# Last phase of a routed expert layer: full tiles first, half tiles last, a third PSUM bank, and an earlier tile table

## What was changed

The last phase takes its nine tiles of 512 slots first and its eight of 256 slots after them, and the index tables are laid out accordingly. From tile 3 on, the first layer's products of a tile rotate over three PSUM banks, and the gelu output over four buffers instead of two; the transposes of a tile's results move two blocks later on TensorE. The second tile table is worked out before the last chunk's statistics, and the pieces of the last routing move to earlier places between tiles; the last chunk's rows are written one tile later on ScalarE. The logits of the last chunk stand ahead of the transposes and products of tile 0.

```diff
-    parts = [SQ] * begins[-1] + [FQ_MAX] + [FQ_MAX, HALF // P] * E
+    parts = [SQ] * begins[-1] + [FQ_MAX] * fulls + [HALF // P] * E
...
+        def hidden_bank(n):
+            return bank[3 + n % 2] if n < 3 * HB else (bank[3], bank[4], bank[7])[n % 3]
+        def bank_free(n):
+            return max((m + 1 for m in range(max(n - 3, 0), n) if hidden_bank(m) is hidden_bank(n)), default=0)
...
-                        wait(act, sm["hbl_ready"], HB * g + (b - 1))
-                        act.activation(h32[:, b % 2, 0:P * parts[g]], H_PS[b % 2][:, 0:P * parts[g]], ACT.Gelu,
+                        wait(act, sm["hbl_ready"], HB * (g - 1) + (b + 1))
+                        act.activation(h32[:, b, 0:P * parts[g]], hidden_bank(HB * g + b)[:, 0:P * parts[g]], ACT.Gelu,
...
             def last_softmax():
-                rows_of(NCH - 1)
                 softmax_exp(NG - 1)
...
-            walk(act, MT, step, {1: last_softmax, **{g + 1: sent_back(i) for g, i in freed.items()}})
+            walk(act, MT, step, {1: last_softmax, 2: lambda: rows_of(NCH - 1), **{g + 1: sent_back(i) for g, i in freed.items()}})
...
                     if c == NCH - 1:
                         first_expert()
+                        tile_counts(1)
...
-                if c == NCH - 1:
-                    tile_counts(1)
...
-            x_low(0, 0)
+            tile_tables(1)
+            dve.wait_ge(sm["route_ready"], 2)
             stats(NCH - 1)
             aggregate(NCH - 1)
             logits(NCH - 1)
+            x_low(0, 0)
             meta(0, 0)
+            route_choice(NG - 1, 0)
...
-            pieces = {(0, 0): lambda: route_choice(NG - 1, 0), (0, 1): lambda: route_choice(NG - 1, 1), (0, 2): last_exponents,
-                      (0, 3): lambda: route_hits(NG - 1), (1, 1): last_slots, (1, 3): next_tiles,
-                      (2, 1): unit_counts, (2, 3): unit_origins,
+            pieces = {(0, 0): lambda: route_choice(NG - 1, 1), (0, 1): lambda: route_hits(NG - 1), (0, 2): last_exponents,
+                      (1, 0): last_slots, (1, 2): lambda: route_weights(NG - 1), (2, 0): unit_counts, (2, 2): unit_origins,
                       (3, 1): full_tables, (4, 1): last_tiles}
...
-                wait(pe, sm["gelu_b"], HB * g + (b - 1))
+                m = HB * g + b
+                wait(pe, sm["gelu_b"], bank_free(m))
...
-                if g == 1:
-                    pe.wait_ge(sm["lg_sb"], NCH)
-                    ranks(NG - 1)
...
                     for b in range(HB):
+                        if b == 2 and prev:
+                            y_transposed(g - 1, 1 - k)
+                        if b == 3 and g == 0:
+                            pe.wait_ge(sm["lg_sb"], NCH)
+                            ranks(NG - 1)
...
-            xt(0, 0)
             r_transposed(NCH - 1)
+            logits(NCH - 1)
+            xt(0, 0)
             pe.wait_ge(w1_loaded[0], 16)
             pe.wait_ge(sm["xb_lo"], 1)
             hidden(0, 0, 0)
-            logits(NCH - 1)
             hidden(0, 0, 1)
```

More of the change, by code:

```diff
@@ L88, in build @@
     MEARLY = max(b - a for a, b in zip(begins[:-1], ends))
-    assert fulls == E + 1
-    parts = [SQ] * begins[-1] + [FQ_MAX] + [FQ_MAX, HALF // P] * E
+    parts = [SQ] * begins[-1] + [FQ_MAX] * fulls + [HALF // P] * E
     col = [sum(parts[:g]) for g in range(MT + 1)]
@@ L497, in _ @@
                 unit = (1, FULL)[k]
-                pool.iota(jfull[:, k, 0:2], [[unit, 2]], base=0, channel_multiplier=0, allow_small_or_imprecise_dtypes=True)
-                pool.iota(jfull[:, k, 3::2], [[unit, E - 1]], base=2 * unit, channel_multiplier=0, allow_small_or_imprecise_dtypes=True)
-                pool.iota(jfull[:, k, 2::2], [[unit, E // 2], [(0, HALF)[k], 2]], base=fulls * unit, channel_multiplier=0, allow_small_or_imprecise_dtypes=True)
+                pool.iota(jfull[:, k, 0:fulls], [[unit, fulls]], base=0, channel_multiplier=0, allow_small_or_imprecise_dtypes=True)
+                pool.iota(jfull[:, k, fulls:LAST], [[unit, E // 2], [(0, HALF)[k], 2]], base=fulls * unit, channel_multiplier=0, allow_small_or_imprecise_dtypes=True)
                 pool.iota(origin[:, k, :], [[CAP, E + 1]], base=0, channel_multiplier=0, allow_small_or_imprecise_dtypes=True)
@@ L547, in _ @@
             for g in range(NG - 1):
-                at = (4, 4, 5)[g]
+                at = (4, 4, 3)[g]
                 dispatch(g, 0, at)
@@ L684, in step @@
                             wait(act, sm["zb_ready"], HB * g + (b + 1 - HB))
-                            act.copy(ht_h[b][:, 0:P * parts[g]], h32[:, b % 2, 0:P * parts[g]]).then_inc(sm["hbh_ready"], 1)
+                            act.copy(ht_h[b][:, 0:P * parts[g]], h32[:, b, 0:P * parts[g]]).then_inc(sm["hbh_ready"], 1)
                         if b == 1 and prev:
@@ L999, in odd_tables @@
                 link(dve.tensor_reduce(ro[:], cmpd[:, 0:E, :], AX_X, ALU.add))
-                dve.tensor_tensor(ej[:, 2:LAST:2], ej[:, 2:LAST:2], eo[:], ALU.min)
-                link(dve.scalar_tensor_tensor(out=rj[:, 2:LAST:2], in0=ro[:], scalar=origin[:, 2, 0:1], in1=rj[:, 2:LAST:2], op0=ALU.add, op1=ALU.min))
+                dve.tensor_tensor(ej[:, fulls:LAST], ej[:, fulls:LAST], eo[:], ALU.min)
+                link(dve.scalar_tensor_tensor(out=rj[:, fulls:LAST], in0=ro[:], scalar=origin[:, 2, 0:1], in1=rj[:, fulls:LAST], op0=ALU.add, op1=ALU.min))
                 dve.tensor_scalar(experts[:, a:b], ej[:, 0:LAST], float(E - 1), None, ALU.min)
@@ L1061, in step @@
                             wait(dve, sm["zb_ready"], HB * g + (b + 1 - HB))
-                            dve.tensor_copy(ht_h[b][:, 0:P * parts[g]], h32[:, b % 2, 0:P * parts[g]]).then_inc(sm["hbh1_ready"], 1)
+                            dve.tensor_copy(ht_h[b][:, 0:P * parts[g]], h32[:, b, 0:P * parts[g]]).then_inc(sm["hbh1_ready"], 1)
                             dve.wait_ge(sm["hbh1_ready"], 2 * g + (b // 2 + 1))
@@ L1065, in step @@
                             dve.wait_ge(sm["hbh_ready"], 2 * g + (b // 2 + 1))
-                        dve.tensor_tensor(ht_l[b][:, 0:P * parts[g]], h32[:, b % 2, 0:P * parts[g]], ht_h[b][:, 0:P * parts[g]].bitcast(F32), ALU.subtract).then_inc(sm["hbl_ready"], 1)
+                        dve.tensor_tensor(ht_l[b][:, 0:P * parts[g]], h32[:, b, 0:P * parts[g]], ht_h[b][:, 0:P * parts[g]].bitcast(F32), ALU.subtract).then_inc(sm["hbl_ready"], 1)
                         if b == 0 and g == 0:
                             held.append(expert_of(1))
-                        if b == 0 and far and g + 2 != begins[1]:
+                        if b == 0 and far:
                             held.append(expert_of(g + 2))
@@ L1074, in step @@
                             meta(g + 1, 1 - k)
-                        if b == 3 and far and g + 2 != begins[1]:
+                        if b == 3 and far:
                             weights1(g + 2, k, held[g + 2])
@@ L1096, in last_slots @@
                 route_slots(NG - 1)
[L1098 to L1103, removed]
             def last_tiles():
@@ L1276, in hidden, with y_transposed @@
             def hidden(g, k, b):
-                wait(pe, sm["gelu_b"], HB * g + (b - 1))
+                m = HB * g + b
+                wait(pe, sm["gelu_b"], bank_free(m))
                 n = P * parts[g]
-                products(H_PS[b % 2][:, 0:n], wuse[k][:, 0, b * P:(b + 1) * P], wuse[k][:, 1, b * P:(b + 1) * P],
+                products(hidden_bank(m)[:, 0:n], wuse[k][:, 0, b * P:(b + 1) * P], wuse[k][:, 1, b * P:(b + 1) * P],
                          xbt_h[:, k, 0:n], xbt_l[:, k, 0:n], True, True).then_inc(sm["preb_ready"], 1)
+            def y_transposed(g, k):
+                pe.wait_ge(sm["yt_ready"], g + 1)
+                wait(pe, sm["yo_ready"], g - 1)
+                for q in range(parts[g]):
+                    last = pe.transpose(YB_PS[k][:, q * D:(q + 1) * D], yt[:, q * P:(q + 1) * P], ident[:])
+                last.then_inc(sm["yT_ready"], 1)
             def step(g, k, now, prev, nxt, far, nth):
@@ L1286, in step @@
                     hidden(g, k, 3)
-                if g == 1:
-                    pe.wait_ge(sm["lg_sb"], NCH)
-                    ranks(NG - 1)
[L1290 to L1295, removed]
+                if prev and not now:
+                    y_transposed(g - 1, 1 - k)
                 if g + 1 in (1, begins[1]):
@@ L1319, in _ @@
                 chunk(c)
+            r_transposed(NCH - 1)
+            logits(NCH - 1)
             xt(0, 0)
-            r_transposed(NCH - 1)
             pe.wait_ge(w1_loaded[0], 16)
```

## The program it belongs to

```python
x = layernorm(x + lru_layer(x))            # y @ W1 -> tanh gelu -> @ W2 inside
xf = x.reshape(-1, D)                      # (4096, 128)
probs = softmax(xf @ Wg)                   # E = 8
weights, indices = top_k(probs, 2)
cw = zeros((T, E)).at[arange(T)[:, None], indices].set(weights)
for e in range(E):
    h = gelu(xf @ W1[e] + b1[e])           # 128 -> 512, exact gelu
    y = h @ W2[e] + b2[e]                  # 512 -> 128
    out = out + y * cw[:, e:e + 1]
x = layernorm(x + out)
```

## The kernel as it stood

| What | Value |
|---|---|
| time, median of 3 runs | 305.42 us (305.35 to 307.97) |
| profiled execution, its own time | 304.98 us |
| span of the profiled execution | 303.2 us |
| TensorE busy | 265.4 us, 88% |
| VectorE busy | 219.0 us, 72% |
| ScalarE busy | 200.2 us, 66% |
| GpSimd busy | 200.5 us, 66% |
| entry to the experts, 106 to 114 us | TensorE busy 4.39 of 8.00 us, granted clock 0.69 |
| first expert tiles, 114 to 130 us | TensorE busy 12.30 of 16.00 us, granted clock 0.71 |
| last phase, 210 to 230 us | TensorE busy 19.84, ScalarE 18.50, VectorE 16.12, GpSimd 13.31 of 20.00 us |

### Its profile

The page is one execution under the profiler, slowest core; times in us unless marked ns, Lnnn a source line. Parts: engine busy times, 40 slices in busy tenths (PEclk is TensorE's granted clock), DMA queues, the critical chain, the costliest instruction groups (busy, mean ns, idle before and its releaser), DMA issues.

```text
span 303.2 us, 4953 instructions
## 1 busy us (share of the span) xinstructions
PE 265.4 (88%) x1215; PEld 193.4 (64%) x1215; DVE 219.0 (72%) x706; ACT 200.2 (66%) x433; POOL 200.5 (66%) x241
## 2 busy tenths in 40 slices
PE   8799999999999959596799999999999999995900
PEld 6445665665665548495689888788888788742300
DVE  2985799687896556678898788778877887602960
ACT  3666745547445633956789898988998898800670
POOL 4479971378678778627777777777755756660870
PEclk9999999999999966879999999999999999997985
DMA  5997111022121573407676754655554463217961
GB/s 95 292 332 209 37 35 35 0 89 79 45 80 62 208 236 106 156 16 240 203 267 198 252 174 133 225 176 195 190 199 165 149 213 129 90 52 272 352 173 35
DMA packets 34900, 46.96 MB, mean 155 GB/s; under 512 B 5048, under 2 KB 25664, under 8 KB 34872
## 3 DMA queue, kind: packets, MB, share of 16 engines
q1 hardware_dynamic: 29412, 37.08, 37.6%
q0 software_dynamic: 4576, 9.45, 9.7%
q10 hardware_dynamic: 884, 0.12, 0.2%
HBM read 16.46 MB, written 13.40 MB: 98 GB/s over the span
## 4 chain that ended last, share of the span: by engine, by line
PE 42%; POOL 16%; DVE 14%; issue 13%; DMA 6%; ACT 5%; SPq 1%; DVEq 0%; ACTq 0%; POOLq 0%
PE bank L1186 11%; POOL slots_d L529 10%; PE bank L1188 9%; PE bank L1187 9%; PE bank L1273 3%; PE bank L1294 3%; DMA late<-slots_d 3%; DVE work L777 2%; POOL rstd L519 2%; PE bank L1241 2%; ACT rt L667 2%; POOL results_d L535 2%; PE bank L1335 1%; POOL early L564 1%; DMA logs<-in_L_attn_nu_log_dram 1%
## 5 line engine op out<-in xcount | busy, mean ns | idle before, releaser
L535 POOL DMA_INDIRECT results_d<-work,dest x79 | 82.2, 1041 | 34.2 <-issue 22.6
L529 POOL DMA_INDIRECT slots_d<-rows,slot_i x64 | 65.9, 1029 | 24.3 <-issue 18.6
L1066 DVE TENSOR_TENSOR h_l<-h,h_h 128x384 fp32r<-128x384 f32 (+2 forms) x104 | 58.8, 566 | 15.2 <-ACT h_h L685 12.7
L680 ACT ACTIVATE h<-bank,buse 128x384 f32<-128x384 f32 (+2 forms) x104 | 61.2, 589 | 10.1 <-PE bank L1188 5.7
L1186 PE MATMUL bank<-h_h,wuse 128*128 128x384 f32 (+2 forms) x104 | 41.0, 395 | 3.9 <-DVE h_l L1066 3.8
L1186 PE MATMUL bank<-xbt_h,wuse 128*128 128x384 f32 (+2 forms) x104 | 38.7, 372 | 3.3 <-ACT h L680 2.6
L1187 PE MATMUL bank<-xbt_l,wuse 128*128 128x384 f32 (+2 forms) x104 | 36.6, 352 | 0.0
L1188 PE MATMUL bank<-xbt_h,wuse 128*128 128x384 f32 (+2 forms) x104 | 36.4, 350 | 0.0
L1188 PE MATMUL bank<-h_h,wuse 128*128 128x384 f32 (+2 forms) x104 | 35.8, 345 | 0.0
L1187 PE MATMUL bank<-h_l,wuse 128*128 128x384 f32 (+2 forms) x104 | 35.8, 344 | 0.0
L608 ACT ACTIVATE h<-bank 128x512 f32<-128x512 f32 x32 | 18.9, 598 | 23.7 <-PE bank L1188 22.9
(11 more groups left out here) (231 smaller groups left out, 534.0 us busy)
## 6 DMA issues: line engine op xcount, KB each, us to landing
wuse<-fw SPq DMA_DIRECT2D x28, 512.0 KB, 3.3
fw<-in_L_ffn_W_dram SPq DMA_DIRECT2D x16, 256.0 KB, 6.4
late<-slots_d SPq DMA_DIRECT2D x9, 260.0 KB
work<-in_L_attn_x3d_dram SPq DMA_DIRECT2D x8, 256.0 KB, 5.8
rows<-rows SPq DMA_DIRECT2D x8, 256.0 KB, 2.7
rows<-results_d SPq DMA_DIRECT2D x4, 512.0 KB, 5.3
work<-results_d SPq DMA_DIRECT2D x4, 512.0 KB, 9.2
out_dram<-fw SPq DMA_DIRECT2D x8, 256.0 KB, 2.3
```

What stands on the lines that cost most here:

```text
L529: pool.indirect_dma_start(out=slots_d, out_offset=bass.IndirectOffsetOnAxis(ap=slot_i[:, k, i:i + 1], axis=0), in_=rows[:, k, i, :], in_of ...
L535: pool.indirect_dma_start(out=results_d, out_offset=bass.IndirectOffsetOnAxis(ap=dest[:, col[g] + q:col[g] + q + 1], axis=0), in_=yo[:, ho ...
L680: act.activation(h32[:, b % 2, 0:P * parts[g]], H_PS[b % 2][:, 0:P * parts[g]], ACT.Gelu, bias=buse[:, k, b:b + 1]).then_inc(sm["gelu_b"], 1)
L1066: dve.tensor_tensor(ht_l[b][:, 0:P * parts[g]], h32[:, b % 2, 0:P * parts[g]], ht_h[b][:, 0:P * parts[g]].bitcast(F32), ALU.subtract).then ...
```

## Timing with the edit

The kernel now needs 2.9% less time.

The time after is 297.82 us (median of 4 runs, 296.82 to 298.71), before 306.7 us in the same comparison (4 runs, 305.35 to 308.29). The ratio is 0.971, with a 95% interval of 0.964 to 0.978: 2.9% faster. The profiled execution of after has a span of 297.0 us; that of before had 303.2 us. The two spans differ by 6.2 us and the medians by 8.9 us, because the profiled execution of before, at 304.98 us, was 1.7 us faster than its median, and that of after, at 298.71 us, 0.9 us slower than its own.

A forecast was written before the change was run, and what follows sets the result against it. TensorE was taken to bound the expert phase, busy 19.8 of 20 us, with ScalarE at 18. Savings of 3.5 + 1 + 3.1 = 7.6 us, all on the path that sets the end, gave 298 us, range 294 to 302.5.

The forecast's parts named there:

- The entry: Entry to the expert phase: of 7.6 us of TensorE waits for slot loads and ScalarE, about 3.5 us are saved.
- The last phase: Nine 512s, then eight 256s: a pair takes 10.3 us in place of 10.41, 1 us in all.
- a 512 near 6.5 us thanks to three banks: Last phase: with three PSUM banks the tiles of 512 slots should come near 6.5 us.
- a 256 bound by ScalarE at 3.8 us: Last phase: tiles of 256 slots in a row are bound by ScalarE at an estimated 3.8 us.
- Behind the last tile: End: only two GpSimd result pieces remain behind the last tile, ending near 268.8 instead of 271.91: 3.1 us less.
- The rival: Last phase: eight short tiles starve for 512 KB weights each, lose 8 us, about 307 us; slower by over 1%: 0.06.

## Afterwards

### Why the prediction was right

The time came out at 297.8 us where 298 were forecast, with 294 to 302.5 as the range, and the direction was right. Its sum was 3.5 us at the entry to the expert layer, 1 us in the last phase and 3.1 us behind the last tile. The last term held. The first came out in size, but not from the waits that it was counted from. The middle one missed, and effects that the sum did not have made up the rest.

**Main cause.** Two parts of the change carry it, in like measure. With the order of the last phase changed alone the kernel took 300.5 us against 306.6, ratio 0.980; with the moves at the entry alone it took 301.2 us, ratio 0.982. The third PSUM bank carries nothing that the runs can show: taking it out of the kernel after gave 298.2 us against 297.8, with intervals that overlap. The two parts alone sum to 11.5 us, and with two banks the change gives 8.4. The moved transposes of the results take the difference: with them alone put back, the rest of the change gives 11.4 us (294.8 us against 306.2), as much as the two parts in sum. That leaves nothing to see for the four gelu buffers either, though no run took them out alone.

**The entry, forecast 3.5 us: right in size, not in what it was counted from.** The prediction took 7.6 us of waits of TensorE, 5.0 for two loads of slots and 2.6 for ScalarE, and counted 3.5 of them as saved: the tile table no longer holds up the load of tile 3, ScalarE's rows and table loads no longer stop TensorE, but tile 3's load now stands behind the later rows. From the first layer's last products to the transposes of tile 3 it took 35.3 us before and 32.1 after. Both gates of that load are as stated. Before, VectorE finished the tile table at 134.76 us and the load left at 135.56; after, it left at 133.72, behind the rows, and with the two swapped in SyncE's queue it left 2.75 us earlier, and the kernel took 296.3 us.

But the waits did not shrink. TensorE stood idle for 9.1 us of this stretch before and for 9.3 after. Only 1.8 of the 5.0 us stood before tile 3; the other 3.2 us, before tile 0, are now filled with the last chunk's transposes and logits. New waits of 1.5 us for that chunk's rows and of 1.3 us for VectorE's split are in their place, and the one at tile 3 is 2.7 us. What fell is TensorE's busy time, from 26.2 to 22.8 us, of which only 0.3 us are work that moved out of the stretch (with the entry's moves alone, where nothing moved out, it is 23.0). That is the granted clock, 0.76 before and 0.88 after, a mean of its two levels, 1.2 and 2.4 GHz. Before, it was at the lower level from 109 to 119 us, after TensorE had stood idle for 3.2 us, and again from 126 to 133 us, after it had waited 2.6 us for ScalarE. After, it was there from 111 to 118 us, and the second fall came only behind the wait of 2.7 us at tile 3. The Trainium skill, page TensorE: Matmul & The Clock Gate, Part 1, says that the clock has these two states and that recent activity selects between them; the rows agree. How much of the 3.2 us the clock gives was not separated: the landing of tile 3's load ends the stretch in both kernels, and no run changed the clock alone.

Missed was another 1.0 us from tile 3 to tile 9 (32.6 to 31.6 us), which was there with the entry's moves alone, and so is not the bank's. There TensorE waited 2.7 us for VectorE's splits before, 0.9 after, and 1.3 with the entry's moves alone.

**The last phase, forecast 1 us: wrong.** This is the step that failed: a 512 near 6.5 us thanks to three banks, and a 256 bound by ScalarE at 3.8 us, for 10.3 us a pair. The sizes came out close, 6.47 and 3.87 us, but neither for the stated reason, and the phase gave 0.1 us. A 512 takes 6.47 us with two banks as well, in a row of 512s in which TensorE is busy 20.0 of 20 us. And a 256 is not at ScalarE's limit at 3.87 us: with the transposes of the results put back to their old place, everything else as after, it took 3.62 us, and the kernel 294.8 us. I had read the move of the transposes out of the diff and given it no price. ScalarE takes its instructions in order, so when a tile's transposes come two blocks later on TensorE, ScalarE waits 0.25 us at the copies of the results, and the next tile's first gelu waits behind them. The Trainium skill, page PSUM — Partial Sum Buffer, Engine vs sequencer instructions, says that ScalarE's queue is strictly first in, first out; the trace agrees, with the gelu of the next tile at 242.24 us, right behind the copies that begin at 241.72. Next to 512s the move costs nothing that shows. So the order gained 1.6 us in this phase by itself, and the transposes' move, in the same change, took 1.7 us back; it took another 1.2 us ahead of tile 3. Why the order gains at all was not tested: a 512 takes 6.47 us and a 256 about 3.6 among tiles of their own size, 10.1 us together, and 10.4 us in turn, where TensorE shows no long wait either (19.84 of 20 us busy).

**Behind the last tile, forecast 3.1 us: right, a little large.** The step was that only two sends of results, not a longer queue, remain behind the last tile. From the last product to the last send it took 6.44 us before and 3.70 after, 2.7 us less, and with the order put back in turn 6.53 us again. There may be something after that too, which the prediction did not have: from the last send to the end the three kernels with tiles in turn took 32.3 to 33.4 us, the five with short tiles last 31.3 to 32.0. With the order alone it is 0.2 us, so it is not shown that the order gives it.

**The rival** was that eight short tiles in a row starve for their 512 KB of weights each, at 4.8 us a tile. They took 3.62 to 3.87 us, and TensorE's waits in them were for VectorE and ScalarE, not for a load. It fell.

**What cancelled.** The unforeseen gains, 1.0 us in tiles 3 to 8 and 0.35 us at the end, stand against 1.2 us that the first layer lost in the profiled execution of after, at a place that the change does not touch. The forecast was within 0.2 us of the median partly by such luck: the spans alone differ by 6.2 us, against the 7.6 of the sum. And it subtracted its 7.6 us from 305.42, where the kernel before took 306.7 in the comparison: the gain by the medians is 8.9 us.

### What to carry to other kernels

Put the tiles with the least work behind them last where an engine that sends results piece by piece ends the phase: here two pieces instead of four in the last tile but one were worth 2.7 us. A move on one engine has its price on the engine that waits in order behind it, so price each such move by the smallest tile that it meets: the transposes two blocks later cost nothing that shows at 512 columns and 0.25 us a tile at 256, and 1.2 us more at the entry, where the last chunk's rows stood behind the waiting copies. And give a load its place in a shared queue by when its data are ready, not by the order of the code: a copy with a later input ahead of it held it for 2.75 us. Look for the next gate too: the stretch became only 1.3 us shorter.

### What the runs showed of the hardware

The first layer of after is 1.2 us longer, from a place that the change does not touch. It begins in the first chunk, where VectorE's two products (L777 before, L782 after) run beside GpSimd's splits of the weights, all between tensors in SBUF. Timeline of VectorE, before and after (start us, us, operation):

```profile
20.71 2.36 DVE L777 TENSOR_TENSOR work<-work,cs 128x512 f32<-128x512 f32 x2
```

```profile
20.79 3.49 DVE L782 TENSOR_TENSOR work<-work,cs 128x512 f32<-128x512 f32 x2
```

And GpSimd's split that starts at the same moment, before and after:

```profile
20.70 1.82 POOL L514 TENSOR_TENSOR fw<-fw 128x512 fp32r<-128x512 f32 x1
```

```profile
20.77 1.28 POOL L520 TENSOR_TENSOR fw<-fw 128x512 fp32r<-128x512 f32 x1
```

The two engines start within 0.02 us of each other, and one of the two is held: before it is GpSimd (1.82 us, and VectorE's first product takes 0.68 us), after it is VectorE (its first product takes 1.81 us, and GpSimd's split 1.28). All eight profiled kernels show one of these two patterns, 2.35 to 2.36 us in four and 3.48 to 3.50 us in the other four, and the first layer ends near 102.7 us in the former and near 103.8 us in the latter. The Trainium skill, page SBUF — State Buffer, SBUF: two separate sides, says that a VectorE operation with two inputs in SBUF and a GpSimd operation that reads SBUF exclude each other for a whole instruction, and that whichever starts first has the port. The trace agrees that one of the two is held. Which one, the recorded starts do not tell: GpSimd's is the earlier in all eight kernels, by 0.01 to 0.02 us, and in four of them GpSimd is the one held. With the one outcome or the other the first layer ended 1.1 us apart, so a difference of this size between two single traces need not come from the change. What decides it, and how often each pattern comes up in one kernel, was not tested.
